# First spline stage of a graph network: both sides of the last axis in one contraction, and who copies the cell weights

## What was changed

The row of an edge is multiplied by near and far weight of the last axis before it is turned, on VectorE, so that 128 values (two sides of 64) are contracted at once against the two knots along that axis, stacked in the partitions. Each group then has 4 results in place of 8. The knots are laid out by cell in SBUF for that, once. The weights of the 4 results are the products of the other two axes. The reduction over 8 becomes two additions. In count rounds VectorE copies the cell's weights, in weight rounds ScalarE does.

```diff
@@ -127,7 +127,9 @@
         pay = sb("pay", [P, G, PC])
         basis_all = sb("basis", [P, G2 * 8])
         basis = basis_all[:, 0:G * 8].rearrange("p (g c) -> p g c", c=8)
-        basis2 = basis_all[:].rearrange("p (g c) -> p g c", c=8)
+
+        ends2 = basis_all[:, 0:2 * G2].rearrange("p (g s) -> p g s", s=2)
+        sides2 = basis_all[:, 2 * G2:6 * G2].rearrange("p (g q) -> p g q", q=4)
         cdst, crow = sb("cdst", [P, G2], I32), sb("crow", [P, G2], I32)
         cell_of = sb("cell_of", [1, G2], I32)
...
@@ -173,11 +175,12 @@
         assert ZT + 2 * BANK <= ZS and 2 * ZS <= U * 8 * H + 2 * N
 
 
-        xprod = arena[:, 0:4 * 8 * H].rearrange("p (h u c f) -> p h u c f", h=2, u=2, c=8)
+        xprod = arena[:, 0:2 * 8 * H].rearrange("p (h u c f) -> p h u c f", h=2, u=2, c=4)
+        xside = arena[:, 2 * 8 * H:3 * 8 * H].rearrange("p (h u s f) -> p h u s f", h=2, u=2, s=2)
+        xT = arena[:, 3 * 8 * H:4 * 8 * H].rearrange("p (h n) -> p h n", h=2)
         X0 = 4 * 8 * H
-        xT = arena[:, X0:X0 + 2 * P].rearrange("p (h n) -> p h n", h=2)
-        xmsg = arena[:, X0 + 2 * P:X0 + 2 * P + XS * 2 * H].rearrange("p (s u f) -> p s u f", s=XS, u=2)
-        X1 = X0 + 2 * P + XS * 2 * H
+        xmsg = arena[:, X0:X0 + XS * 2 * H].rearrange("p (s u f) -> p s u f", s=XS, u=2)
+        X1 = X0 + XS * 2 * H
         xrow = arena[:, X1:X1 + XR * 2 * H].rearrange("p (s u f) -> p s u f", s=XR, u=2)
         msum = arena[:, 0:4 * U * H].rearrange("p (s u f) -> p s u f", s=4, u=U)
         mhot = arena[:, X1:X1 + 2 * B * NP].rearrange("p (b u q) -> p b u q", b=2, u=B)
...
@@ -221,7 +223,8 @@
         t4f = t4[:].rearrange("p j c -> p (j c)")
         wbuf = wb[0:H, :].rearrange("i (k o) -> i k o", o=H)
 
-        wcell = iota16[:, BANK:BANK + 4 * 8 * H].bitcast(F32).rearrange("p (h n) -> p h n", h=2)
+        wcell = iota16[:, BANK:BANK + 4 * 8 * H].bitcast(F32).rearrange("p (h u n) -> p h u n", h=2, u=2)
+
         wboth = wb[:].rearrange("i (k o) -> i k o", o=H)
 
         sT = wb[:, 0:NJ * NP]
...
@@ -426,8 +429,11 @@
                 sp.wait_ge(scattered[b], 8 * T)
             sp.dma_start(pay[:].rearrange("p g c -> p (g c)"), grouped_dram).then_inc(pay_loaded, 16)
             sp.wait_ge(blocks_ready, 1)
-            for u in range(2):
-                sp.dma_start(wboth[u * H:(u + 1) * H], stn2_w.rearrange("k i o -> i k o")).then_inc(loaded_z, 16)
+            knots_of = stn2_w.rearrange("(a k) i o -> k i a o", k=KS)
+            for g in range(2):
+                for c in range(CELLS):
+                    sp.dma_start(wboth[g * H:(g + 1) * H, KS * KS * c:KS * KS * (c + 1), :],
+                                 knots_of[c + g]).then_inc(loaded_z, 16)
             sp.wait_ge(h_ready, 1)
             for p0, p1 in ((0, 112), (112, NP)):
                 sp.dma_start(node_rows(tab_h)[p0:p1], h64[p0:p1]).then_inc(h_stored, 16)
...
@@ -731,30 +737,35 @@
 
             def turn_rows(b):
 
-                pe.wait_ge(x_landed[b % XR], 16 * (b // XR) + 16)
+                pe.wait_ge(x_weighted, b + 1)
                 if b >= 2:
                     pe.wait_ge(x_copied, b - 1)
                 c = (2 + b % 2) * BANK
-                pe.transpose(PS[:, c:c + P], xrow[:, b % XR].rearrange("p u f -> p (u f)"),
-                             ident[:, :]).then_inc(x_turned, 1)
+                for u in range(2):
+                    mm = pe.transpose(PS[:, c + u * P:c + u * P + P],
+                                      xside[:, b % 2, u].rearrange("p s f -> p (s f)"), ident[:, :])
+                mm.then_inc(x_turned, 1)
 
             def knot_products(b):
 
                 pe.wait_ge(x_copied, b + 1)
-                pe.wait_ge(w_copied, b + 1)
+
+                if b < upto[COUNTS]:
+                    pe.wait_ge(w_copied_v, b + 1)
+                else:
+                    pe.wait_ge(w_copied, b - upto[COUNTS] + 1)
                 if b >= 2:
                     pe.wait_ge(x_read, b - 1)
                 for u in range(2):
-                    c = (GSUM0 + 2 * (b % 2) + u) * BANK
-                    half = slice(u * H, (u + 1) * H)
-                    pe.matmul(PS[:, c:c + 8 * H], xT[half, b % 2, :], wcell[half, b % 2, :], start=True,
+                    c = (GSUM0 + b % 2) * BANK + 4 * H * u
+                    pe.matmul(PS[:, c:c + 4 * H], xT[:, b % 2, u * P:(u + 1) * P], wcell[:, b % 2, u], start=True,
                               stop=True).then_inc(x_mm, 1)
 
             def blocks(k):
 
                 pe.wait_ge(agg_copied, 4 + k)
                 if k == 0:
-                    pe.wait_ge(loaded_z, 32)
+                    pe.wait_ge(loaded_z, 2 * CELLS * 16)
                     turn_rows(0)
                 for j in range(NJ):
                     i = k * NJ + j
...
@@ -988,12 +999,9 @@
                 if b >= 2:
                     act.wait_ge(x_mm, 2 * (b - 1))
                 for u in range(2):
-                    half = slice(u * H, (u + 1) * H)
-
-                    for q, (off, k) in enumerate(((0, 0), (KS * KS - CELLS + 1, CELLS - 1))):
-                        cp = nc.scalar.copy(wcell[half, b % 2, 4 * H * q:4 * H * q + 4 * H].rearrange("i (a f) -> i a f", a=2),
-                                            wboth[half, bass.ds(at[u] + off, 2 * KS), :]
-                                            .rearrange("i (a k) o -> i a (k o)", a=2)[:, :, k * H:(k + 2) * H])
+                    cp = nc.scalar.copy(wcell[:, b % 2, u].rearrange("i (a n) -> i a n", a=2),
+                                        wboth[:, bass.ds(at[u], 2 * KS), :]
+                                        .rearrange("i (a k) o -> i a (k o)", a=2)[:, :, 0:2 * H])
                 cp.then_inc(w_copied, 1)
 
             def load_rows(b):
...
@@ -1002,12 +1010,13 @@
 
             def rows_back(b):
 
-                cell_weights(b)
+                if b >= upto[COUNTS]:
+                    cell_weights(b)
                 act.wait_ge(x_turned, b + 1)
                 if b >= 2:
                     act.wait_ge(x_mm, 2 * (b - 1))
                 c = (2 + b % 2) * BANK
-                nc.scalar.copy(xT[:, b % 2], PS[:, c:c + P]).then_inc(x_copied, 1)
+                nc.scalar.copy(xT[:, b % 2], PS[:, c:c + 2 * P]).then_inc(x_copied, 1)
                 if b + XR < NPAIR:
                     load_rows(b + XR)
...
@@ -1027,9 +1036,6 @@
                     for b in range(XR):
                         load_rows(b)
                     count_floats(0)
-
-                    act.wait_ge(loaded_z, 32)
-                    act.wait_ge(agg_copied, 4)
                     rows_back(0)
                 for j in range(NJ):
                     if k * NJ + j + 1 < COUNTS:
...
@@ -1323,10 +1329,12 @@
             CP(cell_of[:], cellf)
             TS(cellq_i, cell_of[:], 2, ALU.arith_shift_right)
             CP(cellq, cellq_i)
-            TT(cellf, cellf, cellq, ALU.add)
+
+            TS(cellf, cellf, float(KS * KS), ALU.mult)
+            link(V.scalar_tensor_tensor(cellf, cellq, 1.0 - CELLS * KS * KS, cellf, ALU.mult, ALU.add))
             TS(cellq_i, cell_of[:], 4, ALU.arith_shift_right)
             CP(cellq, cellq_i)
-            link(V.scalar_tensor_tensor(cellf, cellq, float(KS), cellf, ALU.mult, ALU.add))
+            TT(cellf, cellf, cellq, ALU.add)
             CP(cell_of[:], cellf)
 
             piece = G // 4
...
@@ -1433,25 +1441,59 @@
                 for h in range(2):
                     dve.wait_ge(a_stored[h], 64 * ((NG + 1 - h) // 2) + 64)
 
+            def weighted_rows(b):
+
+                dve.wait_ge(x_landed[b % XR], 16 * (b // XR) + 16)
+                if b >= 2:
+                    dve.wait_ge(x_turned, b - 1)
+                V.tensor_tensor(xside[:, b % 2],
+                                xrow[:, b % XR].unsqueeze(2).broadcast_to([P, 2, 2, H]),
+                                ends2[:, 2 * b:2 * b + 2, :].unsqueeze(3).broadcast_to([P, 2, 2, H]),
+                                ALU.mult).then_inc(x_weighted, 1)
+
+            def cell_weights_v(b):
+
+                at = nc.values_load_multi_w_load_instructions(
+                    cell_of[0:1, 2 * b:2 * b + 2], engines=(mybir.EngineType.DVE,), min_val=0,
+                    max_val=KS ** 3 - KS * KS - KS - 2)[1]
+                if b == 0:
+                    dve.wait_ge(loaded_z, 2 * CELLS * 16)
+                if b >= 2:
+                    dve.wait_ge(x_mm, 2 * (b - 1))
+                for u in range(2):
+                    cp = V.tensor_copy(wcell[:, b % 2, u].rearrange("i (a n) -> i a n", a=2),
+                                       wboth[:, bass.ds(at[u], 2 * KS), :]
+                                       .rearrange("i (a k) o -> i a (k o)", a=2)[:, :, 0:2 * H])
+                cp.then_inc(w_copied_v, 1)
+
             def messages(b):
 
                 h = b % 2
-                c = (GSUM0 + 2 * h) * BANK
+                c = (GSUM0 + h) * BANK
                 dve.wait_ge(x_mm, 2 * b + 2)
```

(26 more changed lines are left out.)

## What the kernel has to compute

```python
pos = pseudo * (KS - 1)                      # KS = 5, three axes
i0 = clip(floor(pos), 0, KS - 2)
frac = pos - i0
basis[e, s] = prod over axes of (frac or 1 - frac)          # s: 8 corners of a cell
idx[e, s] = sum over axes of (i0 + corner) * KS ** (2 - d)
msg[e] = sum over s of basis[e, s] * (h[col[e]] @ W[idx[e, s]])
out[i] = sum over edges with row[e] = i of msg[e] / max(deg, 1) + b
```

## Where the time went without the edit

| what | value |
|---|---|
| median of 3 runs (lowest, highest) | 4768.13 us (4758.87, 4770.89) |
| profiled execution: its time, its span | 4757.8 us, 4756.0 us |
| mean granted clock of TensorE, share of full speed | 0.747 |
| busy, whole span: PE, DVE, ACT, POOL | 2916.1, 3144.9, 1106.5, 2616.4 us |
| five count rounds (2110 to 2740 us): ACT, DVE, PE busy | 550.09, 426.11, 412.32 us |
| the same stretch: clock, DMA share, DMA rate | 0.92, 0.71, 187 GB/s |
| load of a pair's rows, issue to landing: count round, weight rounds | 3.8 us, 21.7 us |

### Profiler output for the unedited kernel

The page is one execution under the profiler, slowest core; times in us unless marked ns, Lnnn a source line. Parts: engine busy times, 40 slices in busy tenths (PEclk is TensorE's granted clock), DMA queues, the critical chain, the costliest instruction groups (busy, mean ns, idle before and its releaser), DMA issues.

```text
span 4756.0 us, 67641 instructions
## 1 busy us (share of the span) xinstructions
PE 2916.1 (61%) x15973; PEld 1949.7 (41%) x15974; DVE 3144.9 (66%) x5505; ACT 1106.5 (23%) x1871; POOL 2616.4 (55%) x2557
## 2 busy tenths in 40 slices
PE   2444086566888888866666666769844777633333
PEld 2223085455665666632222212226643555423332
DVE  7999977665666667656666687872342444466666
ACT  0000000000111111138889844430012333200000
POOL 1477878777603777733333344430017777177776
PEclk9555555777999999988999987876656887655555
DMA  4000003001223433386677697979604877533333
GB/s 162 2 4 4 3 3 53 2 2 29 71 63 79 116 115 113 114 139 177 183 188 192 179 234 181 232 175 217 154 16 147 259 252 248 169 96 95 92 96 84
DMA packets 247031, 563.60 MB, mean 119 GB/s; under 512 B 103628, under 2 KB 149071, under 8 KB 222805
## 3 DMA queue, kind: packets, MB, share of 16 engines
q1 hardware_dynamic: 116968, 429.84, 31.3%
q0 software_dynamic: 87696, 89.40, 9.5%
q10 hardware_dynamic: 42192, 42.22, 3.9%
HBM read 323.96 MB, written 237.25 MB: 118 GB/s over the span
## 4 chain that ended last, share of the span: by engine, by line
POOL 17%; issue 10%; PE 10%; DVE 6%; DMA 6%; ACT 4%; ACTq 3%; SPq 0%; DVEq 0%; POOLq 0%
POOL arena L603 9%; POOL basis L588 7%; DMA arena<-rows_h 4%; PE PS L849 3%; ACT iota L994 3%; PE PS L770 2%; ACTq L985 2%; DVE arena L1447 1%; DVE arena L1441 1%; ACTq L1001 1%; DMA tab_z<-arena 1%; PE PS L798 1%; PE PS L906 1%; PE PS L750 1%; PE PS L808 1%
## 5 line engine op out<-in xcount | busy, mean ns | idle before, releaser
L564 POOL DMA_INDIRECT msgs<-arena,crow x456 | 436.5, 957 | 654.4 <-DVE arena L1447 584.0
L713 PE MATMUL PS<-arena 128*125 x4032 | 655.6, 307 | 65.5 <-issue 26.3
L588 POOL DMA_INDIRECT basis<-tab_t,row x416 | 403.2, 969 | 497.9 <-DMA tab_t<-t 371.4
L576 POOL DMA_INDIRECT arena<-tab_h,cdst x456 | 434.3, 953 | 350.2 <-DVEq L1119 145.7
L713 PEld LDWEIGHTS PS<-arena 128*125 x4032 | 514.9, 138 | 197.2 <-issue 190.1
L603 POOL DMA_INDIRECT arena<-tab_z,row x416 | 449.7, 1081 | 216.1 <-issue 126.4
L542 POOL DMA_INDIRECT rows_dram<-acc,early x392 | 445.2, 1136 | 199.1 <-issue 123.3
L551 POOL DMA_INDIRECT rows_cell<-wide,early x392 | 426.3, 1088 | 123.8 <-issue 123.8
L1447 DVE TENSOR_REDUCE arena<-arena 128x128 f32<-128x1024 f32 x228 | 445.8, 1955 | 7.8
L865 PE MATMUL PS<-wb 128*125 128x32 f32 x832 | 195.7, 398 | 391.0 <-DVEq L1634 391.0
L770 PE MATMUL PS<-arena,cur 125*32 125x448 f32 (+1 forms) x2268 | 312.3, 610 | 200.1 <-ACT arena L1019 156.9
(11 more groups left out here) (267 smaller groups left out, 4911.7 us busy)
## 6 DMA issues: line engine op xcount, KB each, us to landing
tab_z<-arena SPq DMA_DIRECT2D x100, 1120.0 KB
arena<-adjw SPq DMA_DIRECT2D x37, 1367.2 KB
hT<-adj SPq DMA_DIRECT2D x63, 683.6 KB
wide<-adj SPq DMA_DIRECT2D x62, 683.6 KB
adjw<-acc SPq DMA_DIRECT2D x125, 273.4 KB
wide<-adjw SPq DMA_DIRECT2D x19, 1367.2 KB
hT<-adjw SPq DMA_DIRECT2D x19, 1367.2 KB
adj<-acc SPq DMA_DIRECT2D x125, 136.7 KB
```

Of the source, the lines that this page charges most:

```text
L564: nc.gpsimd.indirect_dma_start(out=msgs, out_offset=bass.IndirectOffsetOnAxis(ap=crow[:, 2 * b + u:2 * b + u + 1], axis=0), in_=xmsg[:, b ...
L576: nc.gpsimd.indirect_dma_start(out=hrow[:, n % GS, t, :], out_offset=None, in_=tab_h, in_offset=bass.IndirectOffsetOnAxis(ap=cdst[:, g:g + ...
L588: nc.gpsimd.indirect_dma_start(out=trow[:, g, :], out_offset=None, in_=tab_t, in_offset=bass.IndirectOffsetOnAxis(ap=row2[:, g:g + 1], axi ...
L713: mm = pe.matmul(PS[0:NP, at:at + HW], asrc[:, bass.ds(slot * (4 * LW) + l * LW, NP)], ahot[:, bass.ds(slot * (2 * HW) + n * HW, HW)], sta ...
```

## Forecast, written ahead of the run

ScalarE was taken to set the count rounds at 4.45 us a step, then loads at 3.6 us, loads already setting the weight rounds' floor. 4768 less 120 (count rounds) less 13 (weight rounds) gave 4635 us, range 4595 to 4695 us.

## Measured

Run time went down by 2.4%.

The changed kernel takes 4650.49 us (median of 4 runs, 4639.72 to 4652.84) against 4763.5 us before (4 runs, 4756.52 to 4770.89). The ratio is 0.9758 with a 95% interval from 0.9735 to 0.9781: faster by 2.4%, or 113 us. The forecast was 4635 us, with a range of 4595 to 4695 us.

The account below looks back on a forecast made before the run.

Parts of the forecast that it names:

- the loads would then hold the step at 3.6 us: Count rounds: loads allow 3.4 us a step, 95 us a round at share 0.91; 3.6 us a step taken.
- 3.2 forecast: Count rounds, ScalarE: without 1.43 us of weight copies and with a wider last copy of 0.40 us, 3.2 us a step.
- The DMA share of 0.91: Weight rounds with pairs: DMA share already 0.91, whole-row loads set the floor; the same share applied to count rounds.
- TensorE's columns: Count rounds, TensorE: the same columns in sum and one transpose more.
- all four copies, 1.43 us, off ScalarE as one term: Count rounds: the change takes the four cell-weight copies, 1.43 us of a 4.45 us step, from ScalarE.
- VectorE's chain: Count rounds, VectorE: 0.35 weighting, 0.6 copies, 0.7 product, 0.5 additions, some 0.8 register read, about 3.0 us.
- The strongest counter-case: Count rounds: VectorE's in-order chain takes 4.6 us a step or more, five rounds lose 20 us, 4788 us; slower: chance 0.03.
- 120 were forecast: Five count rounds: 25 steps save 21 us, transfers through the fold some 3 us more a round; 120 us saved.
- 13 were: Two weight rounds with pairs: shorter VectorE chain helps only catching up at round end, 5 to 10 us each; 13 summed.
- 133 forecast: Whole kernel: 120 us from count rounds and 13 from weight rounds, taken off 4768 us.

## Review

### Why the prediction was right, and where its terms were off

The forecast was 4635 us in a range of 4595 to 4695 us; the kernel takes 4650.49 us against 4763.5 us, 113 us less. A step below is one adjacency row with the pair of edge groups laced behind it; a count round has 25 rows.

**The main cause.** In the count rounds of the kernel before, ScalarE was the bound: an expansion of 2.80 us, four copies of cell weights and one copy back, 4.45 us a step without a wait. The new contraction needs two copies of 128 partitions in place of four of 64. With this alone, the copies still on ScalarE, its step is 3.57 us, a count round 103.0 us and not 123.7, and the kernel takes 4654.87 us. With the old contraction and only two of its four copies, all else as before, a round takes 110.2 us and the kernel 4692.48 us (4758.83 us with all four). So fewer copies on the engine that sets the pace bring most of the gain, 13.5 of the 20.7 us a round. Most of the rest goes with the start of the copies: full-height ones, which all begin at partition 0, and the copy back behind them follow each other 0.31 us apart, copies of alternate halves 0.41 to 0.43 us.

**Right: the bound and its successor.** The prediction said that ScalarE's step would fall below what the DMA engines allow and that the loads would then hold the step at 3.6 us. In the changed kernel ScalarE does a step in 2.97 us (3.2 forecast) while the ring of row buffers is full, and then waits for loads at 3.64 us a step on average, with the DMA engines busy 90% or more in every slice, at 255 GB/s. With 77 of 125 partitions of each row loaded the rounds fall from about 101 to about 96 us. Two readings under this step were off without harm. The DMA share of 0.91, taken as what the DMA engines reach in the weight rounds, came from a window that begins 23 us before the first of them and leaves out its end; the whole weight rounds before have 0.86, and the count rounds after reach 0.89 to 0.94. And TensorE's columns were said to stay the same in sum, but two products of 512 columns a pair become two of 256. Its busy time hardly moves, though, in three count rounds from 81.3 to 75.1 us for the products and from 23.7 to 31.8 us for the transposes.

**Not seen: the move to VectorE brings next to nothing.** The prediction took all four copies, 1.43 us, off ScalarE as one term, and did not split the change. With the contraction and its two copies left on ScalarE, the step happens to be 3.57 us, about as long as that of the loads. Moving these two to VectorE saves 12 us over the five count rounds in the traces (542.2 against 530.3 us), and the runs don't tell the two kernels apart (4654.87 and 4650.49 us). With 77 of 125 partitions of each count row loaded, the move was worth 7 us a round (103.0 against 95.7). Moving the old four copies in the old kernel costs 138 us (4904.03 us), as VectorE's chain then takes 5.5 us a step.

**VectorE's chain, nearly right.** It was put at 3.0 us, and measures 3.18 us where it is the bound, in the kernel with the shorter loads. The weighting takes 0.43 us and not 0.35, the two additions 0.73 us and not 0.5; the two copies take 0.50 us and not 0.6; the product, 0.69 us, and the register reads, 0.84 us idle, were as estimated. The strongest counter-case, that this chain would take 4.6 us a step, didn't come true: it took longer than that, 5.5 us, only where it kept the old product and reduction and made the old four copies as well.

**The sum.** In the profiled executions the count rounds gave 113.1 us where 120 were forecast, and the two weight rounds with pairs 14.8 us where 13 were. The weight rounds are held by loads, as said: shortening only these took 35 and 28 us off them. Which part of the change gave the 14.8 us, VectorE's shorter chain, as forecast, or ScalarE's fewer copies, wasn't isolated. The stages changed thus gave 127.9 us of 133 forecast. Further on, in stages with no line changed, 24.0 us of it was lost again; the prediction had no term for that, and it is the larger part of its miss. The time itself missed by 15 us and the gain by 20 (113 of 133), as the kernel before had a median of 4768 us when the forecast was made and of 4763.5 us in the comparison.

**Where those 24 us went.** The last stage gathers rows by 416 indirect transfers of GpSimd, from the first to the last of which 575.1 us passed before and 595.4 us after. An instruction takes 0.95 us as a rule and about 1.96 us in some cases: 16 times before, 33 times after. (Some 90 in each trace take 1.2 to 1.4 us.) Each of these 49 starts just behind VectorE's product of gathered rows and basis, which has both inputs in SBUF, and ends 0.82 us after that product's end. The timeline of the changed kernel shows a transfer that started 0.02 us after the product and kept its 0.94 us, and one that started 0.09 us after it:

```profile
4437.41 1.28 DVE L1668 TENSOR_TENSOR arena<-arena,basis 128x1024 f32<-128x1024 f32 x1 [1.10 <-DMA arena<-tab_z,row]
4437.43 0.94 POOL L609 DMA_INDIRECT arena<-tab_z,row  x1 [0.30 <-issue]
...
4459.80 1.23 DVE L1668 TENSOR_TENSOR arena<-arena,basis 128x1024 f32<-128x1024 f32 x1 [1.03 <-DMA arena<-tab_z,row]
4459.89 1.96 POOL L609 DMA_INDIRECT arena<-tab_z,row  x1 [0.30 <-issue]
...
4465.09 0.94 POOL L609 DMA_INDIRECT arena<-tab_z,row  x1 [0.30 <-issue]
```

The Trainium skill, "SBUF — State Buffer", section "Who interferes with whom", has that a VectorE instruction with two SBUF inputs contends with a GpSimd instruction that reads SBUF. The start of all 49 long ones inside such a product agrees with that; that reading is the part of the GpSimd instruction held up isn't shown. In the traces of all eight kernels a transfer that starts before this product, or up to about 0.045 us after its start, keeps 0.95 us, and one that starts later within it doesn't end before 0.82 us after its end. The stage's time follows the count of long ones: 570.7 us with 13 of them, 583.4 with 22, 597.3 with 35. The three traces with the old contraction have 13 to 16, the five with the new one 22 to 35, with the same code in this stage. So a few hundredths of a microsecond in the order of two starts decide; why the new contraction shifts them isn't settled.

**Why halving the number of copies counts, and not their bytes.** A ScalarE copy of 64 partitions by 256 values takes 400 ns, one of 128 partitions by 256 values 402 ns. On VectorE the two take 300 and 291 ns. Before and after, the copies of a pair move the same number of values. The Trainium skill, "VectorE: DVE Perf Modes", section "The TRN2 errata — SBUF-src ops pay a fixed extra latency per instruction", gives 224 cycles plus the elements in a partition at 1.2 GHz for a ScalarE copy within SBUF, so 400 ns for 256 elements as an estimate. The trace agrees, with 400 and 402 ns.

### What to carry to other kernels

Before work is moved from the engine that sets the pace, ask what a cheaper form of it on the same engine gives: here two full-height copies in place of four half-height ones reached what the next bound, the loads, allowed, and the move on top changed the kernel's time by nothing measurable (4654.87 and 4650.49 us). Write down the floors one behind the other (ScalarE 3.57 us, loads about 3.6 us, VectorE 3.18 us, 2.97 us with a full ring): the gain ends at the highest one that is left. An engine that is to take work over needs its register reads counted in, 0.84 us of idle time per step here where other work ran beside the load of the registers, 1.30 us where none did.

### What the runs showed of the hardware that was not expected

- ScalarE's instructions overlap: behind a copy from PSUM that lasts 0.38 us, the next instruction starts 0.27 us after the copy's start (2340.28 and 2340.55 us). A copy twice as wide thus cost the step nothing: in the kernel before the expansion starts 0.29 us after the start of the 0.27 us copy (2531.63 and 2531.92 us). Busy times of neighbours can't simply be added.
- A copy starts before the one ahead of it has ended where both begin at the same partition, and only after it where they begin at partitions 0 and 64 by turns: 0.31 against 0.41 us from start to start on ScalarE, 0.21 against 0.29 us on VectorE (256 f32 values in a partition).
- An indirect transfer of GpSimd that starts more than about 0.045 us into a VectorE product with both inputs in SBUF ends no sooner than 0.82 us after that product, so that it takes up to 2.0 us in place of 0.95 us; one that starts earlier isn't held. With 17 more of the long ones, a stage without any change took 20 us more.
- Loads of 0.8 MB rows mixed with rows of pairs and scattered messages filled the DMA engines at 255 GB/s in a count round, with 2,507 bytes to a packet. From 2650 to 2800 us, in the first weight round, they were full at 238 GB/s in the same kernel with 3,108 bytes to a packet, and at 195 GB/s with 2,206 bytes and a share of 0.96 once the big loads were shortened. So the rate at which the engines are full depends on the mix, and not on the mean packet alone.
